# A decoder layer on one core: the second scores of the cross-attention moved four units later, and new places between the score steps

## The edit

The second scores of a batch begin four units later than before (at unit 6 of the step of that batch instead of unit 2). Both transposes of the maxima of a batch now lie in its own step, at places 1 and 5; the projections of q, k and v lie at places 3 and 7 of even steps and 3 of odd ones, so that each place has at most one user of bank 0. The weighted values come half a step to one step later, the read-outs on ScalarE (of maxima, values, transposes) change their unit, the output projection and its sum move from odd to even steps, and the normalisation behind them to the odd step after that. One more step ends the cross-attention. The normalisation factors on GpSimd are computed with fewer instructions. The core of the diff:

```diff
             f_first()
             x_step(B + 2, B + 2)
             f_second()
+            x_step(B + 3, B + 3)
 
...
 
         def s2_tile(m, k, t):
 
-            return (m, k, t - 2) if t >= 2 else (m - 1, k - 1, t + 6)
+            return (m, k, t - 6) if t >= 6 else (m - 1, k - 1, t + 2)
 
         block = ctx.enter_context(nc.Block())
...
@@ -455,14 +456,19 @@
                 pool.wait_ge(x_var, done(n))
                 wait_free(pool, x_h, n, 2)
                 link(rstd_of(var, 1, r, 1))
-                link(g.tensor_tensor(q, r, r, ALU.mult))
-                link(g.tensor_tensor(nmr, mean, r, ALU.mult))
-                link(g.tensor_tensor(q, q, var, ALU.mult))
-                link(g.tensor_tensor(nmr, nmr, half[:, 3:4], ALU.mult))
-                link(g.tensor_tensor(q, q, half[:, 2:3], ALU.add))
-                link(g.tensor_tensor(q, q, half[:, 0:1], ALU.pow))
-                link(g.tensor_tensor(bi, nmr, q, ALU.mult))
-                g.tensor_tensor(sc, r, q, ALU.mult).then_inc(x_st, 1)
+                g.tensor_scalar(nmr, mean, r, -1.0, ALU.mult, ALU.mult)
+                link(g.tensor_scalar(q, var, r, r, ALU.mult, ALU.mult))
+                link(rstd_of(q, 2, q, 1))
+                g.tensor_tensor(sc, r, q, ALU.mult)
+                g.tensor_tensor(bi, nmr, q, ALU.mult).then_inc(x_st, 1)
+                pool.wait_ge(x_st, done(n))
+                g.tensor_scalar(x_sb[:, n, :], ysum[:, u], r, nmr, ALU.mult, ALU.add).then_inc(x_x2, 1)
+
+            def h_split(n):
+                tok = slice(n * P, n * P + P)
+                pool.wait_ge(x_hte, done(n))
+                link(g.tensor_copy(hT[:, 0, :, tok], hTf[:]))
+                g.tensor_tensor(hT[:, 1, :, tok], hTf[:], hT[:, 0, :, tok].bitcast(F32), ALU.subtract).then_inc(x_hlo, 1)
 
...
             def x_step(m, k):
-                if k % 2 and valid(k, m, 3):
-                    rotated(pair_of(m, k, 3), 1)
-                if valid(k, m, 2):
-                    masked_keys(m + 2)
-                if k % 2 == 0 and valid(k, m, 4):
-                    rotated(pair_of(m, k, 4), 0)
-                if k % 2 == 0 and valid(k, m, -4):
-                    n = pair_of(m, k, -4)
-                    pool.wait_ge(x_hte, done(n))
-                    tok = slice(n * P, n * P + P)
-                    link(g.tensor_copy(hT[:, 0, :, tok], hTf[:]))
-                    g.tensor_tensor(hT[:, 1, :, tok], hTf[:], hT[:, 0, :, tok].bitcast(F32), ALU.subtract).then_inc(x_hlo, 1)
-                if k % 2 == 0 and valid(k, m, 4):
-                    low_part(pair_of(m, k, 4), 0)
-                if k % 2 and valid(k, m, 3):
-                    low_part(pair_of(m, k, 3), 1)
-                if k % 2 and valid(k, m, -3):
-                    n = pair_of(m, k, -3)
-                    norm_factors(n)
-                    g.tensor_scalar(x_sb[:, n, :], ysum[:, n % 2], xst[:, n % 2, 0:1], xst[:, n % 2, 1:2],
-                                    ALU.mult, ALU.add).then_inc(x_x2, 1)
+                if k % 2 == 0:
+                    if valid(k, m, 2):
+                        masked_keys(m + 2)
+                    if valid(k, m, 4):
+                        rotated(pair_of(m, k, 4), 0)
+                        low_part(pair_of(m, k, 4), 0)
+                else:
+                    if valid(k, m, 3):
+                        rotated(pair_of(m, k, 3), 1)
+                    if valid(k, m, -5):
+                        norm_factors(pair_of(m, k, -5))
+                    if valid(k, m, 2):
+                        masked_keys(m + 2)
+                    if valid(k, m, 3):
+                        low_part(pair_of(m, k, 3), 1)
+                    if valid(k, m, -5):
+                        h_split(pair_of(m, k, -5))
 
...
@@ -581,42 +583,42 @@
                             wait_free(sc, x_pv, 2 * mb + tb // 4, 2)
                         a.activation(px[:, tb // 4, S2_HEAD[tb % 4]].rearrange("p c q -> p (c q)"), bank[:, 5 + t % 2, :], ACT.Exp,
                                      scale=float(XD) ** -0.5).then_inc(x_exp, 1)
-                    if t == 3 and k % 2 and valid(k, m, -3):
-                        n = pair_of(m, k, -3)
+                    if t == 2 and k % 2 and valid(k, m, 3):
+                        high_part(pair_of(m, k, 3), 1)
+                    if t == 2 and valid(k, m, 0):
+                        evac_m(m, k, 0)
+                    if t == 3 and valid(k, m, -2):
+                        sc.wait_ge(x_pv, done(2 * (m - 2) + 1))
+                        wait_free(sc, x_tn, m - 2, 1)
+                        a.copy(pvs[:].rearrange("p g q -> p (g q)"), bank[:, 7, :]).then_inc(x_pvs, 1)
+                    if t == 4 and k % 2 == 0 and valid(k, m, -4):
+                        n = pair_of(m, k, -4)
                         sc.wait_ge(x_ont, done(n))
                         wait_free(sc, x_y, n, 1)
                         a.copy(ont[:], bank[:, 1, 0:D]).then_inc(x_onte, 1)
-                    if t == 1 and valid(k, m, 0):
-                        evac_m(m, k, 1)
-                    if t == 3 and k % 2 and valid(k, m, 3):
-                        high_part(pair_of(m, k, 3), 1)
-                    if t == 6 and k % 2 == 0 and valid(k, m, -4):
-                        n = pair_of(m, k, -4)
-                        sc.wait_ge(x_ht, done(n))
-                        wait_free(sc, x_hlo, n, 1)
-                        for c in range(2):
-                            last = a.activation(hTf[:, c, :], bank[:, 1, P * c:P * c + P], ACT.Copy, scale=rmsc[:, c:c + 1])
-                        last.then_inc(x_hte, 1)
-                    if t == 5 and valid(k, m, -1):
-                        sc.wait_ge(x_pv, done(2 * (m - 1) + 1))
-                        wait_free(sc, x_tn, m - 1, 1)
-                        a.copy(pvs[:].rearrange("p g q -> p (g q)"), bank[:, 7, :]).then_inc(x_pvs, 1)
-                    if t == 5 and valid(k, m, 1):
-                        evac_m(m + 1, k + 1, 0)
-                    if t == 6 and k % 2 == 0 and valid(k, m, 4):
-                        high_part(pair_of(m, k, 4), 0)
-                    if t == 2 and k % 2 == 0 and valid(k, m, -4):
-                        n = pair_of(m, k, -4)
-                        sc.wait_ge(x_st, done(n))
-                        wait_free(sc, x_ht, n, 2)
-                        a.activation(hx[:, n % 2], ysum[:, n % 2], ACT.Identity, bias=xst[:, n % 2, 4:5],
-                                     scale=xst[:, n % 2, 3:4]).then_inc(x_h, 1)
                     if t == 4 and k % 2 and valid(k, m, 1):
                         n = pair_of(m, k, 1)
                         sc.wait_ge(x_v, done(n))
                         wait_free(sc, x_pv, 4 * n + 3, 8)
                         a.copy(vst[:, n % 2].rearrange("p c b h r -> p (c b h) r")[:, :, 0:XD],
                                bank[:, 0, 0:D].rearrange("p (n d) -> p n d", d=XD)).then_inc(x_vst, 1)
+                    if t == 4 and k % 2 and valid(k, m, -5):
+                        n = pair_of(m, k, -5)
+                        sc.wait_ge(x_st, done(n))
+                        wait_free(sc, x_ht, n, 2)
+                        a.activation(hx[:, n % 2], ysum[:, n % 2], ACT.Identity, bias=xst[:, n % 2, 4:5],
+                                     scale=xst[:, n % 2, 3:4]).then_inc(x_h, 1)
+                    if t == 6 and valid(k, m, 0):
+                        evac_m(m, k, 1)
+                    if t == 6 and k % 2 and valid(k, m, -5):
+                        n = pair_of(m, k, -5)
+                        sc.wait_ge(x_ht, done(n))
+                        wait_free(sc, x_hlo, n, 1)
+                        for c in range(2):
+                            last = a.activation(hTf[:, c, :], bank[:, 1, P * c:P * c + P], ACT.Copy, scale=rmsc[:, c:c + 1])
+                        last.then_inc(x_hte, 1)
+                    if t == 7 and k % 2 == 0 and valid(k, m, 4):
+                        high_part(pair_of(m, k, 4), 0)
 
...
-                    if t == 1 and valid(k, m, -2):
-                        n, b = (m - 2) // 2, (m - 2) % 2
-                        ve.wait_ge(x_tn, done(m - 2))
+                    if t == 1 and valid(k, m, -3):
+                        n, b = (m - 3) // 2, (m - 3) % 2
+                        ve.wait_ge(x_tn, done(m - 3))
...
-                    if t == 4 and k % 2 == 0 and valid(k, m, 4):
-                        rotate(pair_of(m, k, 4), 0)
-                    if t == 0 and k % 2 and valid(k, m, 3):
-                        rotate(pair_of(m, k, 3), 1)
-                    if t == 6 and k % 2 and valid(k, m, -3):
-                        n = pair_of(m, k, -3)
+                    if t in (3, 7) and k % 2 == 0 and valid(k, m, 4):
+                        rotate(pair_of(m, k, 4), t // 7)
+                    if t == 5 and k % 2 == 0 and valid(k, m, -4):
+                        n = pair_of(m, k, -4)
...
             def maxima_rows(b, gr):
                 pe.wait_ge(x_max, done(8 * b + 4 * gr + 3))
```

(92 more changed lines are left out.)

## The program it belongs to

```
x = layernorm(x + self_attention(x))          # 16 heads of 16
x = layernorm(x + cross_attention(x, ctx))    # the change acts here
x = layernorm(x + moe(rmsnorm(x)))            # 8 experts, top 2, and a shared one

def cross_attention(x, c):        # x, c: 16 batches of 64 channels x 256 positions, 8 heads of 8 channels
    q, k, v = proj(x, Wq, bq), proj(c, Wk, bk), proj(c, Wv, bv)
    q, k = rotary(q), rotary(k)
    p = softmax(q^T k / sqrt(8))  # 256 x 256 for each head
    return proj(p v, Wo, bo)
```

## Where the time went without the edit

| what | value |
|---|---|
| median of 3 runs | 379.97 us (379.49 to 381.22) |
| the profiled execution | 375.96 us, span of its instructions 374.2 us |
| mean granted TensorE clock | 0.954 of full speed |
| busy: TensorE (PE) | 309.6 us, 83% of the span |
| busy: VectorE (DVE) / ScalarE (ACT) / GpSimd (POOL) | 224.1 / 168.1 / 183.5 us |
| one pair of steps, 180 to 200 us: PE / DVE / ACT / POOL busy | 16.21 / 13.77 / 13.33 / 12.51 us of 20 |

### Profiler output for the unedited kernel

One profiled execution on the slowest core, in us unless ns is written; L12 is line 12 of the kernel. 1 busy time (PEld: TensorE's weight loads), 2 busy tenths in 40 slices (PEclk: granted clock), 3 DMA queues, 4 the chain that ended last, 5 costly groups with the idle time before them and its releaser, 6 DMA issues.

```text
span 374.2 us, 6092 instructions
## 1 busy us (share of the span) xinstructions
PE 309.6 (83%) x2166; PEld 198.7 (53%) x2166; DVE 224.1 (60%) x427; ACT 168.1 (45%) x357; POOL 183.5 (49%) x246
## 2 busy tenths in 40 slices
PE   4996999998538697979798787998778999999990
PEld 1471443334424454545455554554456788888880
DVE  1229899987535767667575766775215336444656
ACT  1121443333011656666676666777727334334320
POOL 6069999991362625465556474633473022222203
PEclk9998999999955999999999999999996999999996
DMA  7800000000313131524343434310000052111003
GB/s 268 279 1 2 0 2 0 3 1 2 113 56 127 45 127 45 171 86 151 105 139 95 135 90 142 101 29 3 2 0 0 5 182 102 56 56 58 0 2 112
DMA packets 16621, 27.04 MB, mean 72 GB/s; under 512 B 2632, under 2 KB 9160, under 8 KB 16592
## 3 DMA queue, kind: packets, MB, share of 16 engines
q1 hardware_dynamic: 16592, 26.66, 22.0%
HBM read 19.15 MB, written 7.37 MB: 71 GB/s over the span
## 4 chain that ended last, share of the span: by engine, by line
PE 61%; POOL 17%; DVE 8%; issue 8%; ACT 4%; DMA 2%; SPq 0%; POOLq 0%; DVEq 0%; ACTq 0%
PE bank L1069 13%; PE bank L961 7%; POOL a_masked L423 6%; PE bank L987 6%; PE bank L1101 6%; PE bank L874 4%; PE bank L972 4%; PE bank L997 4%; POOL a_masked L437 4%; DVE b_rope L745 3%; PE bank L950 3%; PE bank L1051 2%; PE bank L878 2%; PE bank L928 2%; PE bank L910 1%
## 5 line engine op out<-in xcount | busy, mean ns | idle before, releaser
L756 DVE TENSOR_REDUCE b_nmax<-bank 128x2 f32<-128x512 f32 x128 | 83.6, 684 | 45.1 <-PE bank L987 45.1
L582 ACT ACTIVATE x_px<-bank 128x512 f32<-128x512 f32 x128 | 71.8, 596 | 34.2 <-PE bank L997 33.1
L987 PE MATMUL bank<-b_kmx,b_qk 64*128 64x512 f32 x128 | 50.6, 475 | 7.7 <-POOL b_kmx L472 4.2
L1069 PE MATMUL bank<-b_hT,b_w_r 128*128 128x512 f32 x216 | 54.8, 404 | 0.0
L997 PE MATMUL bank<-b_qk,b_kmx 64*128 64x256 f32 x256 | 49.1, 315 | 2.9 <-ACT x_px L582 1.8
L472 POOL TENSOR_TENSOR b_kmx<-b_qk,b_con 128x512 fp32r<-128x512 f32 x32 | 32.6, 1040 | 27.3 <-DMA b_qk<-xscr 27.0
L1069 PEld LDWEIGHTS bank<-b_hT,b_w_r 128*128 128x128 f32 x216 | 40.7, 194 | 8.5
L423 POOL TENSOR_TENSOR a_masked<-a_QT,b_con 128x1024 f32<-128x1024 f32 x16 | 37.5, 2362 | 0.5 <-PE bank L928 0.5
L987 PEld LDWEIGHTS bank<-b_kmx,b_qk 64*128 64x128 f32 x128 | 24.4, 196 | 23.9 <-issue 17.2
L502 POOL TENSOR_TENSOR b_w_r<-b_wgu,b_w_r 128x512 fp32r<-128x512 f32 x9 | 11.6, 1288 | 49.9 <-ACT b_w_r L625 49.9
L997 PEld LDWEIGHTS bank<-b_qk,b_kmx 64*128 64x128 f32 x256 | 32.3, 188 | 6.6 <-ACT x_px L582 2.2
(11 more groups left out here) (134 smaller groups left out, 503.9 us busy)
## 6 DMA issues: line engine op xcount, KB each, us to landing
b_qk<-xscr SPq DMA_DIRECT2D x48, 128.0 KB, 2.6
xscr<-b_hilo SPq DMA_DIRECT2D x8, 512.0 KB, 2.7
f_wb<-wrows SPq DMA_DIRECT2D x8, 512.0 KB, 3.8
b_wgu<-in_wgu SPq DMA_DIRECT2D x9, 256.0 KB, 2.9
xscr<-b_hilo SPq DMA_DIRECT2D x8, 256.0 KB, 3.0
b_wdn<-in_wdn SPq DMA_DIRECT2D x9, 128.0 KB, 2.8
p_xT<-in_xT SPq DMA_DIRECT2D x2, 512.0 KB, 5.4
b_x<-in_x SPq DMA_DIRECT2D x1, 1024.0 KB, 10.9
```

The costliest lines, as they stand in the source:

```text
L582: a.activation(px[:, tb // 4, S2_HEAD[tb % 4]].rearrange("p c q -> p (c q)"), bank[:, 5 + t % 2, :], ACT.Exp, scale=float(XD) ** -0.5).the ...
L756: v.tensor_reduce(nmax[:, (k + 1) % 2, gr, c, 2 * hp:2 * hp + 2], bank[:, s1_bank(m + 1, t), :].rearrange("p (h k) -> p h k", h=2), AX.X, ...
L987: mm(bank[:, s1_bank(m + 1, t), :], qk[r, s, gr, 0, P * c:P * c + P], kmx[r, s, gr].rearrange("p h k -> p (h k)"), start=True, stop=True). ...
L1069: last = mm(bank[:, GU[i % 2] + u, :], w_r[:, (i // 2) % WRING, wp, (2 * u + c) * F:(2 * u + c) * F + F], hT[:, hp, c, t], start=n == 0, s ...
```

## Measured

The kernel now needs 5.4% more time.

The changed kernel takes 400.61 us (median of 4 runs, 398.67 to 402.70) against 379.74 us before (379.49 to 381.22): a ratio of 1.0542, 95% interval 1.0473 to 1.0611, so 5.4% or 20.9 us slower. The two profiled executions lie further apart than that: spans of 400.1 and 374.2 us, a difference of 25.9 us, as the profiled execution of before (375.96 us) was faster than its timed ones and that of after (401.92 us) a little slower than their median.

The account below looks back on a forecast made before the run. TensorE was taken to set the pace in the cross-attention, with at most 19.6 us to win there. The sum was 380 + 9 (steps) + 1.5 (later second scores) + 8 (tail) = 398 us; no range given, other side about 370 us.

Parts of the forecast that it names:

- the wait for the rotation would go: TensorE in the cross-attention: the 13.7 us wait for the rotation should go, as it now runs beside other TensorE work.
- waits for the read-out of the maxima would take its place: Cross-attention projections: 12 waits before q and k (10.2 us) and 7 before v (8.5 us), behind ScalarE's exponential.
- the wait for the values would stay: TensorE in the cross-attention: the 5.9 us wait for the values' read-out of bank 0 stays.
- the transposes would wait for the hTf copies: Odd steps, unit 7: transposes wait for two hTf copies behind exponential and maxima, 1.4 us six times (8 us).
- The steps together: Cross-attention steps: 33 us of waits stand where about 24 us stood, 9 us more.
- Later second scores: At the end of the cross-attention: the second scores come later and add 1.5 us.
- The tail: Behind the last second scores: two normalisation chains run one after the other with little under them, about 8 us more.
- The case for the other side: ScalarE finishes its read-outs before TensorE's scores end; most of 19.6 us goes, only the tail remains: about 370 us.

## Looking back

### Why the prediction came true, and which of its terms were mis-sized

The forecast was 398 us, 18 us more than before; measured were 400.61 us, 20.9 us more. **The main cause is the place of the maxima's read-out in ScalarE's program.** With this read-out alone moved one unit earlier the kernel took 382.81 us, 17.8 us less, and the steps took 141.3 us instead of 158.6 (from the first to the last of the first scores). The second cause is the order behind the last scores: with that alone altered the kernel took 392.67 us, 7.9 us less. With both, and with the hTf copies (the read-out of the transposed normalised rows, also on ScalarE) one unit earlier, it took 371.38 us, 2.2% below the kernel before. These gains are together more than the 20.9 us lost, because the new places on TensorE save time of their own once the read-outs no longer take it away: 141.3 us for the steps is 10.1 us less than before.

That the sum came so close is partly luck. Its terms add up to 18.5 us; in the traces the steps cost less than forecast and the later second scores and the tail more, 23.7 us together, and the two profiled executions lie 5 us further apart than the medians.

- **That the wait for the rotation would go: right.** Before, TensorE waited 13.7 us for it from 130 to 275 us. After, the rotation has no entry from 130 us on; it runs beside the other work of the places.
- **That waits for the read-out of the maxima would take its place: right, and this decided.** 10.2 us ahead of the q and k projections and 8.5 us ahead of v were forecast; 9.0 and 7.6 us were measured. In ScalarE's program the read-out stood behind an exponential whose scores TensorE issued after the maxima. In one odd step of the changed kernel, the transpose of the maxima was done at 188.05 us, ScalarE sat idle for 0.89 us until the exponential at 189.56, the read-out came at 190.34, and the projection of v started at 190.85, 1.12 us late. The Trainium skill states such an order for ScalarE ("TensorE: Matmul & The Clock Gate", section "Architectural detail: the array is 16× 32×32, not 1× 128×128": strict FIFO); the rows agree, since the ready read-out did not overtake the exponential in its 0.89 us of idle time.
- **That the wait for the values would stay: right**, 5.9 us before and 5.6 us after, though the profile of the changed kernel puts it down to a reduction on VectorE, of data that the waiting transpose does not read.
- **That the transposes would wait for the hTf copies: right in the wait, too large in the time.** 8 us were forecast and 8.8 us measured, but with the copies alone one unit earlier the wait fell to 0.8 us and the time only by 4.3 us, to 396.31 us. In the step read, the copies ahead of the exponential made the next scores take 0.98 us instead of 0.66: a wait in the list is not a gain of the same size.
- **The steps together: 9 us more forecast, 7.2 us measured** from the first to the last of the first scores, 158.6 us against 151.4. Not all of them are waits: the granted clock was 0.83 in 130 to 140 us and in 150 to 160 us, where it was 1.00 before. The kernel with only the tail reordered has the same steps; its clock was 1.00 in these two stretches, and its steps took 156.2 us. So the steps themselves cost about 5 us by that execution, and the term was too large.
- **Later second scores: 1.5 us forecast, 3.5 us measured**, between the last first scores and the last second scores. In the trace these second scores, with no first scores beside them, wait for exponentials, up to 0.68 us each time; no run tests this term by itself.
- **The tail: the right mechanism, too small.** About 8 us were forecast for two normalisation chains in a row, and 13.0 us were measured. TensorE's waits for the two chains are 4.49 and 4.80 us where it had 1.1 us for one before; with the first gate/up and logits run under the last chain, and the sixth pair's factors ahead of the splitting of weights, 7.5 us of the 13.0 came back in the trace. The forecast left out the first gate/up at the lower clock, 4.79 us for what took 3.15 us before, and the 0.81 us for the hTf copies ahead of it.
- **The case for the other side**, that ScalarE would be through with its read-outs before TensorE had finished its scores, so that only the tail would remain, about 370 us: it did not happen as the change was written. With the maxima's read-out moved alone, the waits for the hTf copies and for the values, the later second scores and the tail remained, and the kernel took 382.81 us; 371.38 us came only with the tail reordered as well.

What stays open: the spans of the two profiled executions differ by 25.9 us, the medians by 20.9 us, so each term from the traces may be too large by a part of that; and what the later second scores would cost by themselves.

### What to carry to other kernels

When a shared PSUM bank changes its users, look not only at where TensorE's users stand but at where the engine that reads the bank out has that read-out in its own program: it belongs directly behind the producer's place, not behind an instruction whose input TensorE issues later. One unit on ScalarE was worth 17.8 us here. When a pipeline is made deeper, write down what still runs beside its last chain; here moving 7 us of independent matmuls behind the last projection, and one short chain ahead of a long split, gave 7.9 us back.

### What was not expected of the hardware

The granted clock of TensorE fell after the long waits of the tail and stayed low for the work behind them. Windows of the kernel after (us, busy time of each engine, granted clock, DMA share, GB/s):

```profile
290.00:300.00 10.00, 8.35 (x30) 6.36 (x28) 1.62 (x6) 2.25 (x3) 0.73 (x1) 0.79 0.00 0
300.00:310.00 10.00, 3.62 (x8) 2.11 (x8) 1.39 (x3) 2.40 (x6) 4.63 (x11) 0.55 0.00 0
```

A window's clock is a mean of stretches at full speed (1.00) and at half (0.50, TensorE's lower level of 1.2 GHz): in windows of 2 us it was 0.50 from 288 to 294 us and 1.00 from 296 to 298 us. Twelve gate/up matmuls behind a wait of 4.49 us took 4.79 us, against 3.15 us before; six matmuls of the second logits, behind waits of 4.80 and 2.53 us, took 2.93 us, against 1.74 us for the same six of the first logits. The kernel before had this too, though less: its second logits, behind waits of 1.10 and 1.98 us, took 2.68 us, its first 1.57 us. So an idle stretch cost more than its own length. The clock also fell in the steps: the sixteen matmuls of the weighted values took 1.94 us at 131 and at 152 us of the kernel after, where the waits just before were 1.13 and 0.80 us, and 1.07 us in its later steps.
